# A two-layer graph network on one core: sources matched by a matmul and a ReLU, messages scattered as three bfloat16 parts

**Trace summary.** One profiled execution on the slowest core, in us unless ns is written; L12 is line 12 of the kernel. 1 busy time (PEld: TensorE's weight loads), 2 busy tenths in 40 slices (PEclk: granted clock), 3 DMA queues, 4 the chain that ended last, 5 costly groups with the idle time before them and its releaser, 6 DMA issues.

```text
span 3595.3 us, 97613 instructions
## 1 busy us (share of the span) xinstructions
PE 2925.4 (81%) x36481; PEld 2653.7 (74%) x36481; DVE 2201.1 (61%) x3991; ACT 1550.9 (43%) x3339; POOL 1558.5 (43%) x1627
## 2 busy tenths in 40 slices
PE   2678878878888888887887888469999999999997
PEld 1577777777777777777776777448888888888887
DVE  6355655555655555566555566447777777777775
ACT  2444333433333434333343344355555555555553
POOL 3477776677777677777677777000000000000000
PEclk9688888888888888888888888679999999999998
DMA  7477777877777787777778875324444444444442
GB/s 226 108 201 209 206 196 190 205 206 202 207 208 191 198 209 203 211 201 194 190 198 211 214 206 151 63 53 76 74 74 74 74 74 74 74 74 74 74 74 50
DMA packets 914064, 539.25 MB, mean 150 GB/s; under 512 B 701164, under 2 KB 868064, under 8 KB 913880
## 3 DMA queue, kind: packets, MB, share of 16 engines
q1 hardware_dynamic: 862168, 428.75, 51.0%
q0 software_dynamic: 51584, 109.05, 10.1%
q10 hardware_dynamic: 256, 0.68, 0.1%
HBM read 245.68 MB, written 292.66 MB: 150 GB/s over the span
## 4 chain that ended last, share of the span: by engine, by line
PE 46%; POOL 19%; issue 13%; DMA 10%; DVE 6%; ACT 4%; SPq 1%; ACTq 0%; DVEq 0%; POOLq 0%
PE ps_w L805 25%; POOL edge_store L493 19%; PE ps_r L792 8%; DMA arena<-edge_store 7%; PE ps_b L777 6%; PE ps_p L767 4%; DMA edge_store<-side,slot_idx 2%; DVE counted L1066 1%; DVE arena L1153 1%; ACT arena L607 1%; DVE arena L1157 1%; PE ps_w L814 1%; ACT acc L580 1%; PE ps_p L753 1%; ACT dst_rel L601 1%
## 5 line engine op out<-in xcount | busy, mean ns | idle before, releaser
L493 POOL DMA_INDIRECT edge_store<-side,slot_idx x1612 | 1550.7, 962 | 699.6 <-issue 482.2
L805 PE MATMUL ps_w<-arena 128*64 128x128 f32 x10400 | 1411.9, 292 | 34.3 <-ACT window L614 34.3
L805 PEld LDWEIGHTS ps_w<-arena 128*64 128x64 f32 x10400 | 1228.9, 147 | 102.8 <-ACT window L614 37.5
L1157 DVE TENSOR_TENSOR arena<-ps_c,dst_rel 128x1024 f32<-128x1024 f32 (+1 forms) x728 | 807.1, 1109 | 482.8 <-PE ps_w L805 474.0
L637 ACT ACTIVATE arena<-arena 128x512 f32<-128x512 f32 (+1 forms) x728 | 425.3, 584 | 1362.7 <-PE ps_w L805 1162.1
L1121 DVE TENSOR_SCALAR arena<-arena,iota_p 125x512 bf16<-125x512 bf16 (+1 forms) x1352 | 481.2, 362 | 778.2 <-ACT arena L607 708.5
L607 ACT ACTIVATE arena<-ps_b 125x512 bf16<-125x512 f32 (+1 forms) x1352 | 751.3, 577 | 172.2 <-PE ps_b L777 152.4
L777 PE MATMUL ps_b<-ident_b,marks_b 128*125 128x128 bf16 x5200 | 572.2, 238 | 280.8 <-ACT dst_rel L601 280.8
L792 PE MATMUL ps_r<-tab,arena 125*128 125x64 bf16 x15600 | 705.9, 196 | 99.4 <-DVE arena L1121 99.4
L792 PEld LDWEIGHTS ps_r<-tab,arena 125*128 125x128 bf16 x15600 | 582.5, 100 | 236.6 <-issue 177.0
L777 PEld LDWEIGHTS ps_b<-ident_b,marks_b 128*125 128x125 bf16 x5200 | 426.9, 146 | 296.6 <-issue 252.3
(11 more groups left out here) (112 smaller groups left out, 632.2 us busy)
## 6 DMA issues: line engine op xcount, KB each, us to landing
edge_store<-zeros SPq DMA_DIRECT2D x52, 3300.0 KB
arena<-edge_store SPq DMA_DIRECT2D x104, 1650.0 KB, 9.7
side<-attr SPq DMA_DIRECT2D x156, 256.0 KB
edge_store<-side,slot_idx POOLq DMA_INDIRECT x1612, 2.3
side<-attr SPq DMA_DIRECT2D x52, 224.0 KB
side<-attr SPq DMA_DIRECT2D x156, 64.0 KB
acc_kept_l<-acc SPq DMA_DIRECT2D x2, 1562.5 KB, 9.6
side<-attr SPq DMA_DIRECT2D x52, 56.0 KB
```

The source lines that it names most:

```text
L493: pool.indirect_dma_start(out=store, in_=stage[:, c, i, :], in_offset=None, out_offset=bass.IndirectOffsetOnAxis(ap=slot_idx[:, s, t + i:t ...
L805: last = pe.matmul(ps_sum, msg[:, slot, t, :], dst_match[:, slot, t, :], start=(u == 0 and t == 0), stop=(u == NU - 1 and t == nt - 1))
L1157: dve.tensor_tensor(dst_match[:, slot, 0:nt, :], iota.unsqueeze(1).broadcast_to([P, nt, WINDOW]), dst_rel[:, s, j:j + nt].unsqueeze(2).bro ...
```

**Timings so far.**

- Time, median of 3 runs: 3604.0 us
- The profiled execution's own time, and its span: 3597.13 us, 3595.3 us
- Busy share of the span: PE, DVE, ACT, POOL: 81%, 61%, 43%, 43%
- The 1612 indirect scatters of GpSimd (L493): 1550.7 us busy, 962 ns each, and 482.2 us of issue between them
- 800 to 1400 us (layer 0): PE, DVE, ACT, POOL busy, clock: 489.45, 344.98, 236.62, 430.16 us of 600; 0.86
- 2700 to 3100 us (layer 1): PE, DVE, ACT, POOL busy, clock: 370.33, 288.39, 208.90, 0.00 us of 400; 1.00
- Moved by DMA, 800 to 1400 us and 2700 to 3100 us: 203 GB/s, 74 GB/s

**Reference program.**

```python
h = relu(layernorm(x))
msg = relu(h[src] + (edge_attr_16 @ W_edge.T + b_edge))          # layer 0
agg = segment_sum(msg, dst, num_segments=6250)
h = (h + agg) @ W1.T + b1
h = relu(gamma * (h - mean(h, 0)) * rsqrt(var(h, 0) + 1e-5) + beta)
x = x + h @ W2.T + b2

h = relu(layernorm(x))
Y = relu(concat([h[src], edge_attr_64], 1) @ M_W.T + M_b)        # layer 1
Z = segment_sum(Y, dst, num_segments=6250)
x = x + relu(concat([h, Z], 1) @ U_W.T + U_b)
```

**Change tried.** Other ways to match, to scatter, and to set a group's range.

- Sources. Each edge carries four bfloat16 marks: the source's row r, r squared in two parts, and the destination relative to the group's first destination. The three source marks are turned into rows on 3 partitions by way of DRAM: ScalarE stores them and loads them back in layer 0, and layer 1 loads the stored rows. One matmul over these 3 rows, 512 columns wide, gives 2pr - r*r for a whole half, and ScalarE's ReLU with the bias 1 - p*p makes the one-hot matrix. The 50 matmuls a group that spread marks become 13, and VectorE's comparison goes.
- Messages. VectorE takes from the float32 message its upper 16 bits twice, which leaves three bfloat16 parts. In layer 1 GpSimd does the second subtraction. The scatter uses the bfloat16 one-hot matrix of destinations as weights and streams the 192 columns of the three parts: 50 bfloat16 matmuls for a group. A group's sum is then copied by ScalarE, and three float32 matmuls add up the parts and turn them.
- Ranges. A group's range begins at its first destination, so the reductions over all destinations ahead of layer 0 go, and a test of the ranges joins the one at the end of layer 0.

```diff
-        marks = sb("marks", [P, TILES, 2])
+        marks = sb("marks", [P, TILES, MARKS], BF16)
         column = sb("column", [P, TILES])
-        acc = sb("acc", [D, ACC_COLS])
+        acc_and_rows = sb("acc_and_rows", [P, ACC_COLS])
+        iota_b = sb("iota_b", [P, WINDOW], BF16)
+        spread_w = sb("spread_w", [P, NODE_P], BF16)
+        one_less_square = sb("one_less_square", [P, 2])
+        group_sum = sb("group_sum", [P, 2, PARTS * D])
+        col_right = sb("col_right", [P, 2, 32])
...
-        dst_match = cols(arena, at, 2 * UNIT * WINDOW).rearrange("p (s t w) -> p s t w", s=2, w=WINDOW)
-        at += 2 * UNIT * WINDOW
+        dst_match = cols(arena, at, UNIT * WINDOW).bitcast(BF16).rearrange("p (s t w) -> p s t w", s=2, w=WINDOW)
+        at += UNIT * WINDOW
         pre = cols(arena, at, 2 * UNIT * D).rearrange("p (s t d) -> p s t d", s=2, d=D)
         at += 2 * UNIT * D
-        msg = cols(arena, at, 2 * UNIT * D).rearrange("p (s t d) -> p s t d", s=2, d=D)
-        at += 2 * UNIT * D
-        spread_src = cols(arena, at, UNIT * P).bitcast(BF16).rearrange("p (s h e) -> p s h e", s=2, h=2)
-        at += UNIT * P
+
+        msg = cols(arena, at, 2 * UNIT * PARTS * D).rearrange("p (s t k d) -> p s t k d", s=2, k=PARTS, d=D)
+        msg_upper = cols(arena, at, 2 * UNIT * PARTS * D).bitcast(BF16)\
+            .rearrange("p (s t k h) -> p s t k h", s=2, t=UNIT, h=2)[:, :, :, :, 1]
+        at += 2 * UNIT * PARTS * D
         src_match = cols(arena, at, UNIT * P).bitcast(BF16).rearrange("p (s h e) -> p s h e", s=2, h=2)
+        acc = acc_and_rows[0:D, :]
+
+        row = acc_and_rows[D:D + PARTS, 0:CAP * NODE_COLS].bitcast(BF16).rearrange("k (s p j) -> k s j p", s=2, j=NODE_COLS)
+        row_flat = acc_and_rows[D:D + PARTS, 0:CAP * NODE_COLS].bitcast(BF16).rearrange("k (s n) -> k s n", s=2)
...
-        ps_sum = ps_w[0:D, 0:WINDOW]
-        ps_post = ps_w[D:2 * D, 0:WINDOW]
-        col_ps = [ps_c[:, WINDOW + s * 32:WINDOW + (s + 1) * 32] for s in range(2)]
+        ps_sum = ps_w[:, 0:PARTS * D]
+
+        ps_turned = ps_c[0:D, 0:WINDOW]
+        ps_post = ps_c[D:2 * D, 0:WINDOW]
...
+            def split_last(m, s, u):
+
+                d, (j, nt) = dense_sems[1], UNITS[u]
+                slot = (s + u) % 2
+                pool.wait_ge(d.rest_split, units(m, u))
+                pool.tensor_tensor(msg[:, slot, 0:nt, 2, :], msg[:, slot, 0:nt, 1, :], msg_upper[:, slot, 0:nt, D:2 * D],
+                                   ALU.subtract).then_inc(d.parts_done, 1)
+
+            with pool.Fori(0, TURNS) as n:
+                for s in range(2):
+                    for u in range(NU):
+                        split_last(n * 2 + s, s, u)
...
-                act.activation(stage[:, c, 0:nt, META:META + 2], marks[:, bass.ds(m * BATCH + t, nt), :], ACT.Copy)\
+                act.activation(stage_marks[:, c, 0:nt, :], marks[:, bass.ds(m * BATCH + t, nt), :], ACT.Copy)\
...
-            def read_meta(layer, n, s):
-                d, m, at = dense_sems[layer], n * 2 + s, (1 - layer) * D
+            def read_marks(layer, n, s):
+                d, m, at = dense_sems[layer], n * 2 + s, 2 * (1 - layer) * D
                 act.wait_ge(d.e_landed[s], n * 16 + 16)
-                act.activation(marks_b[:, s, :], edge[s][:, :, at], ACT.Copy).then_inc(d.meta_done, 1)
-                act.activation(dst_rel[:, s, :], edge[s][:, :, at + 1], ACT.Identity, bias=minus_base[:, bass.ds(m, 1)])\
-                    .then_inc(d.meta_done, 1)
-
-            def copy_spread(layer, n, s, i):
+                act.activation(marks_b[:, s, :, :], edge[s].bitcast(BF16)[:, :, at:at + MARKS].rearrange("p j k -> p k j"),
+                               ACT.Copy).then_inc(d.meta_done, 1)
+
+            def store_row(n, s):
+                m = n * 2 + s
+                act.wait_ge(dense_sems[0].meta_done, m + 1)
+                act.dma_start(mark_rows[bass.ds(m, 1)].rearrange("a k (p j) -> p (a k) j", j=NODE_COLS),
+                              marks_b[:, s, 0:PARTS, :]).then_inc(row_stored[s], 16)
+
+            def load_row(n, s):
+                m = n * 2 + s
+                act.wait_ge(row_stored[s], n * 16 + 16)
+                act.sem_inc(act_released, 1)
+                act.dma_start(row_flat[:, s, :], mark_rows[bass.ds(m, 1)].rearrange("a k n -> (a k) n"))\
+                    .then_inc(dense_sems[0].row_landed[s], 16)
+
+            def match_src(layer, n, s, i):
+
                 d, nt = dense_sems[layer], HALVES[i][1]
-                act.wait_ge(d.bcast_done, halves(n * 2 + s, i))
-                act.activation(spread_src[0:NODE_P, (s + i // 2) % 2, i % 2, 0:nt * P], ps_b[(s + i) % 2][0:NODE_P, 0:nt * P],
-                               ACT.Copy).then_inc(d.copied, 1)
+                act.wait_ge(d.spread_done, halves(n * 2 + s, i))
+                act.activation(src_match[0:NODE_P, (s + i // 2) % 2, i % 2, 0:nt * P], ps_b[(s + i) % 2][0:NODE_P, 0:nt * P],
+                               ACT.Relu, bias=one_less_square[0:NODE_P, 1:2]).then_inc(d.src_matched, 1)
+
+            def copy_sum(layer, m, s):
+                d = dense_sems[layer]
+                act.wait_ge(d.scattered, units(m, NU - 1) + 2)
+                act.wait_ge(d.sum_turned, m + 1)
+                act.activation(group_sum[:, s, :], ps_sum, ACT.Copy).then_inc(d.sum_copied, 1)
 
             def copy_window(layer, m, s):
                 d = dense_sems[layer]
-                act.wait_ge(d.scattered, units(m, NU - 1) + 2)
+                act.wait_ge(d.sum_turned, m + 3)
                 act.wait_ge(d.weighted, m + 1)
-                act.activation(window[:, s, :], ps_sum, ACT.Copy).then_inc(d.window_copied, 1)
+                act.activation(window[:, s, :], ps_turned, ACT.Copy).then_inc(d.window_copied, 1)
 
             def begin(layer):
-                read_meta(layer, 0, 0)
+                read_marks(layer, 0, 0)
+                if layer == 0:
+                    store_row(0, 0)
+                    load_row(0, 0)
                 for i in range(2):
-                    copy_spread(layer, 0, 0, i)
+                    match_src(layer, 0, 0, i)
...
+                        copy_sum(layer, m - 1, 1 - s)
+                    if u == 3 and not first:
                         copy_window(layer, m - 1, 1 - s)
                     for i in range(2 * u + 2, min(2 * u + 4, NH)):
-                        copy_spread(layer, n, s, i)
-                    if u == NU - 1 and not last:
-                        read_meta(layer, n + s, 1 - s)
-                        for i in range(2):
-                            copy_spread(layer, n + s, 1 - s, i)
+                        match_src(layer, n, s, i)
+                    if u == NU - 1 and layer == 0 and not last:
+                        load_row(n + s, 1 - s)
                     act.wait_ge(d.rows_used, units(m, u) + 2)
                     act.wait_ge(d.scattered, units(m, u))
-                    act.activation(msg[:, slot, 0:nt, :], pre[:, slot, 0:nt, :], ACT.Relu).then_inc(d.relu_done, 1)
+                    act.activation(msg[:, slot, 0:nt, 0, :], pre[:, slot, 0:nt, :], ACT.Relu).then_inc(d.relu_done, 1)
                     if more and 2 <= u < 6:
                         evacuate(m + 2, s, 2 * u - 4)
                         evacuate(m + 2, s, 2 * u - 3)
+                    if u == NU - 2 and not last:
+                        read_marks(layer, n + s, 1 - s)
+                        if layer == 0:
+                            store_row(n + s, 1 - s)
+                    if u == NU - 1 and not last:
+                        for i in range(2):
+                            match_src(layer, n + s, 1 - s, i)
                 if last:
+                    copy_sum(layer, m, s)
                     copy_window(layer, m, s)
...
             def spread_marks(layer, n, s, i):
                 d, m, (j, nt) = dense_sems[layer], n * 2 + s, HALVES[i]
                 if i == 0:
-                    pe.wait_ge(d.meta_done, m * 2 + 2)
-                pe.wait_ge(d.copied, halves(m, i))
-                for t in range(nt):
-                    last = pe.matmul(ps_b[(s + i) % 2][0:NODE_P, t * P:(t + 1) * P],
-                                     marks_b[:, s, j + t:j + t + 1].broadcast_to([P, NODE_P]), ident_b[:, :],
-                                     start=True, stop=True)
-                last.then_inc(d.bcast_done, 1)
+                    pe.wait_ge(d.row_landed[s], n * 16 + 16)
+                pe.wait_ge(d.src_matched, halves(m, i))
+                pe.matmul(ps_b[(s + i) % 2][0:NODE_P, 0:nt * P], spread_w[D:D + PARTS, :], row[:, s, j:j + nt, :],
+                          start=True, stop=True).then_inc(d.spread_done, 1)
 
             def gather(layer, n, s, i):
                 d, m, (j, nt) = dense_sems[layer], n * 2 + s, HALVES[i]
                 u = i // 2
                 slot = (s + u) % 2
-                pe.wait_ge(d.src_matched, halves(m, i))
```

(131 more changed lines are left out.)

175 lines of the change are left out of this document (74 added, 101 removed).

**Outcome.** Slower: a run takes 40.6% more time than it did.

The changed kernel takes 5070.23 us (median of 10 runs), the kernel before 3604.82 us (median of 10). The ratio is 1.406, with a 95% interval of 1.404 to 1.409: it is slower by 41%. The profiled execution took 5068.85 us, its span is 5067.0 us.

What follows compares the result with a forecast made beforehand. TensorE was taken to limit layer 1 and GpSimd's scatters to pace layer 0. From 3604 us, 235 came off in layer 1 and 10 ahead of layer 0, giving about 3360 us, between 3270 and 3460.

Steps and rivals of the forecast that it cites:

- 13 spreading matmuls at about 3 us a group: Layer 1, TensorE: spreading of marks, busy 5.2 us a group before, becomes 13 matmuls at about 3 us.
- The sum of 2.5 us a unit in layer 1: Layer 1: TensorE and VectorE nearly tie at 2.5 us per unit, for 18 us a group.
- the 4 to 6 us that were forecast: Layer 1, TensorE: a group's scatter, busy 12.4 us before, becomes 50 bfloat16 matmuls of 192 columns, 4 to 6 us.
- GpSimd's subtraction, 949 ns, fits beside that: Layer 1: GpSimd's subtraction of 949 ns fits beside VectorE's work of about 2.4 us per unit.
- the forecast of 18 us: Layer 1: a group falls from 22.6 to 18 us; 52 groups give back 4.5 us each, about 235 us.
- The terms that the forecast lists for TensorE: Layer 1, per group: scatter 4 to 6 us, 13 spreading matmuls about 3, turning the sum 1.
- Layer 0 keeps its time, give or take 70 us: Layer 0: faster TensorE work and the added subtractions and marks' trip about cancel, leaving about 41.7 us a group.
- The trip was estimated at 7 us: Layer 0: the marks go out to DRAM and back before the first match, estimated at 7 us.
- the loop through GpSimd's scatters: Layer 0: last scatter, 10.52 us row load, four dense units, GpSimd again; spans two groups, so half a difference counts.
- the way to end slower: Layer 0: 20 us trip and VectorE's subtractions delaying evacuations lose 7 us a group, total about 3720 us; slower 0.05.
- The removed reductions give back about 10 us: Ahead of layer 0: removing the reductions gives back about 10 us.

**Why the prediction was wrong.**

The forecast was 3360 us and faster; the change made the kernel slower, 5070.23 us against 3604.82. The main cause is the matching by rows of marks. With the matching kept and the message part of the change undone, the kernel took 5894.18 us; the whole change, which has the three-part scatter as well, is 824 us below that. Two things in the matching cost most. The marks lie in SBUF by partition, so that TensorE's stream of 512 columns takes every 50th bfloat16 element; streaming them in the order in which they lie (the columns then belong to other edges, the work is the same) took 533 us off. And in layer 0 the marks go out to DRAM and back ahead of each group's first match; leaving the load out, with the step and the 3 rows (73 us) already gone, took off another 449 us. That kernel took 4014.95 us. The 410 us that it is still above the kernel before lie in layer 1 (27.2 against 22.6 us a group) and in layer 0 (44.7 against 41.7).

1. **"13 spreading matmuls at about 3 us a group."** This is the step that failed first, in the term for the spreading. They took 13.6 us a group, 1.08 us each (0.62 for the last, of 256 columns), more than the 50 matmuls they replace (5.2 us busy a group). I counted columns and didn't look at the access pattern in the diff, `"k (s p j) -> k s j p"`, a step of 100 bytes. In the order in which they lie, a spreading took 0.62 us from start to start at a clock of 0.50 and 0.36 at 1.00, so that the 12 of full width and the short last one (0.40 and 0.25 us) would make 7.8 and 4.6 us a group. The estimate of 3 us was thus short even for a stream without the step; with it a spreading took 1.08 and 1.03 us, whichever the clock, and the term came to 4.5 times its forecast. "Advanced Engine Details and Errata" of the Trainium skill, section "SBUF Cachelines", says that SBUF has 16-byte lines and that a different line at each access costs speed; the trace agrees, with 1.03 us against 0.36.

2. **Only 3 rows in the contraction.** The prediction gave that no price, and it was the first rival of the step. With 64 rows and the step kept, the spreading stayed at 1.10 us and the kernel at 5027.28 us, so this is worth 43 us, or 73 without the step. "TensorE: Matmul & The Clock Gate" of the Trainium skill, section "Why this matters for your kernels", says that a single matmul over 32 rows takes the time of one over 128; between 3 and 64 rows these runs agree, with means of 1105 and 1104 ns with the step, and 0.62 us for both at half clock without it. What the 3 rows cost goes with the clock of layer 1: 0.51 against 0.54 with the step, 0.58 against 0.69 without.

3. **TensorE's clock was taken as unchanged.** The sum of 2.5 us a unit in layer 1 stands on durations at a clock of 1.00, and the clock was 0.51. The scatter shows it: eight matmuls of 192 columns took 1.40 us at half clock, 8.8 us a group, and in a run without step and 3 rows and with further matmuls added, whose clock was 0.87, they took about 0.7 us in the stretches at full clock, 4.4 us a group, the lower end of the 4 to 6 us that were forecast. Twelve gathers took 0.77 us at half clock and 0.45 at full clock; by these rows, an estimate, the half clock costs some 8 us a group in scatter and gathers, beside the 10.6 us by which the spreading exceeds its forecast. With the messages in float32, the clock of layer 1 was 0.70 with the step and 3 rows, and 1.00 without them; the group took 40.9 and 23.6 us. So step and 3 rows together also take the clock down, though TensorE's records cover 97 and 95% of the time. With the three parts the clock was 0.51, and only 0.69 without step and rows: there TensorE stood 4.3 us at each group's end, and then ran at half clock for some 14 of the next group's 27 us. Which of these sets the clock stays open: in the changed kernel with the step alone taken away it was 0.58, with the 3 rows alone 0.54, and with 22 wide matmuls a group added 0.66.

4. **"GpSimd's subtraction, 949 ns, fits beside that."** It took 1092 ns in the changed kernel and 1338 ns where the step and the rows were out of the way, and VectorE's match of destinations beside it 1230 to 1253 ns, where it was 1111 before, and 1111 in layer 0 of the changed kernel, where GpSimd doesn't subtract. In the changed kernel this was hidden behind TensorE, whose matmuls waited only 1.1 us of 1000 for GpSimd. With step and rows gone it came to light: moving the subtraction to VectorE and the next group's match ahead of the last ReLU, both in one run, took layer 1 from 27.2 to 22.3 us a group. Even so it was no better than the 22.6 us before, with VectorE 89% busy: the forecast of 18 us missed that the message chain has a price too. The terms that the forecast lists for TensorE also make only 14 us a group (22.6 - 12.4 - 5.2 and then 5, 3 and 1 added), 2.0 us for each of 7 units and not 2.5; that error leaned to the slow side and hid nothing.

5. **"Layer 0 keeps its time, give or take 70 us."** It took 58.6 us a group instead of 41.7. The trip was estimated at 7 us; in one turn, with 283 GB/s moved in all, the store took 3.57 and the load 7.52 us, and TensorE waited 12.4 us a group for the load (210.9 us in 17 groups). The larger error is what it was added to. I put it into the loop through GpSimd's scatters, where only half counts. But ScalarE stores a group's marks only after unit 5 (the sixth of seven) of the group before, so the trip begins when the dense step is nearly over, and with TensorE at a clock of 0.58 that step takes 44 us: longer than GpSimd's scatters, forecast at 39 us a group and 42.5 here (1.37 us apiece). The loop was then the dense step and the trip in series, and GpSimd waited for it. Named as the way to end slower was a trip of 20 us; the strided stream, which was not named at all, weighed more (533 us against 449).

6. **"The removed reductions give back about 10 us."** Nothing came back there: the load of the first group's rows began at 141.52 us, 10.7 us later than before. The reductions are gone from the chain that ended last, but 12.6 us of new work of VectorE on the marks stand on it ahead of layer 0:

```profile
44.09 3.59 DVE marks L1108
...
54.57 1.91 DVE marks L1116
56.47 1.60 DVE arena L1117
58.10 1.91 DVE marks L1119
60.03 3.60 DVE marks L1121
```

What stays open: with step, 3 rows and load gone, layer 0 still takes 44.7 us a group. GpSimd's scatters fill it, at 1111 ns each with 204 us of issue for 694 of them, 1.40 us apiece where it was 1.26 before. Taking the message part out shortened the scatters from 1090 to 1044 ns (without step and 3 rows, the trip kept) and from 1076 to 1033 (in the changed kernel), where they took 962 before: about 45 ns go with the message part, and what causes the rest no run shows.

**What to carry to other kernels.**

When a change replaces many small matmuls by a few wide ones, cost the wide ones by the step of the streamed operand in the diff, not by its column count. A sum of durations that were read at one clock holds only while that clock is granted, and here the change took it from 1.00 to 0.51 in layer 1: read the granted clock beside every duration that is carried over, and ask what will stand still at each group's end. A round trip through DRAM is hidden only if its start doesn't wait for the work that it is to hide behind.

**What the runs showed of the hardware.**

- A 512-column bfloat16 stream with a step of 100 bytes took 1.08 us at a clock of 0.50 and 1.03 us at 1.00; without the step 0.62 and 0.36 us, from start to start of the next matmul.
- TensorE's records covered 97% of layer 1 while the granted clock was 0.51: a full timeline is no sign of the higher clock.
- The trip of 37.5 KB through DRAM took 3.57 and 7.52 us in the middle of layer 0 (283 GB/s moved in all, 1550 to 1563 us), and for its last group (33 GB/s, 3135 to 3144 us) 2.31 and 3.12 us:

```profile
3137.75 2.31 DMA mark_rows<-marks_b
3140.16 3.12 DMA acc_and_rows<-mark_rows
```

- GpSimd's subtraction of 512 columns took 949 ns before, and a mean of 1338 ns beside a VectorE that was busy 644 us of 1000; VectorE's match of 1024 took 1253 ns beside it and 1106 without it.
